# Later query stores, an earlier first sum, and states cleared by POOL

## The edit

In `l0_attention` ACT stores only the first chunk of query parts while the chunks are made; it stores the other seven after the first window's query stacks have landed, ahead of its first window. In `l1_latents` DVE scales the column `gq` itself (the separate block `scale_column` is gone), and POOL clears the three states, one in each of the first three groups; `l1_other_blocks` clears nothing. In `l1_shared` the down projection and the sum of chunk 0 come ahead of the up projection and the hidden rows of chunk 1; the later chunks keep their order.

```diff
--- before.py
+++ after.py
@@ -863,9 +863,8 @@
 
             for g in range(CHUNKS):
                 move_queries(g)
-                if g >= 1:
-                    store_queries(g - 1)
                 if g == 1:
+                    store_queries(0)
                     move_context(0)
                 if g == 2:
                     round_keys(0)
@@ -874,7 +873,10 @@
                 if g == 5:
                     act.wait_ge(sem["rows_set"], ONE + 3)
                     move_values(0, 0)
-            store_queries(CHUNKS - 1)
+
+            act.wait_ge(sem["q_stacked"], ONE + Q_STACK)
+            for g in range(1, CHUNKS):
+                store_queries(g)
             act.wait_ge(sem["state_ready"], ONE + 1)
             each_window(act, live, last, n, window)
             end = act.snap(n)
@@ -1703,7 +1705,7 @@
             each(dve, body)
 
 
-def l1_latents(nc, x_sb, ident, gain, shift, wkv, gk, wq, gq, qbd, klT, vl):
+def l1_latents(nc, x_sb, ident, gain, shift, wkv, gk, wq, gq, qbd, klT, vl, states):
 
 
     GROUPS = NT // GT // 2
@@ -1723,7 +1725,7 @@
         sem = [{n: a.sem(f"l_{n}{h}") for n in (
             "var_ready rstd_ready xn_ready xnT_ps xnT_sb kv_ps sq_sb v_sb ms_ready rms_ready nr_ready nT_ps "
             "nT_sb").split()} for h in HALVES]
-        expo_set, steps = a.sem("l_expo_set"), a.sem("l_steps")
+        expo_set, steps, scaled, cleared = (a.sem("l_" + n) for n in "expo_set steps scaled cleared".split())
         block = st.enter_context(nc.Block())
         tile_of = lambda g, h, i: (g * 2 + h) * GT + i
 
@@ -1749,6 +1751,9 @@
                 if g + 1 < GROUPS:
                     row_roots(g + 1)
                 head_roots(g)
+                if g < len(states):
+                    pool.memset(states[g][0], states[g][1]).then_inc(cleared, 1)
+            pool.wait_ge(cleared, len(states))
 
         @block.tensor
         def _(pe):
@@ -1814,6 +1819,7 @@
                                              scale=gq[of])
                     ins.then_inc(sem[h]["nT_sb"], 1)
             move_rows(0)
+            act.wait_ge(scaled, 1)
             for g in range(GROUPS):
                 square(g)
                 move_values(g)
@@ -1872,6 +1878,7 @@
                                                 ps_kq[c][h][:].rearrange("p t (h d) -> p t h d", d=D1), by_head,
                                                 ALU.mult)
                     ins.then_inc(sem[h]["nr_ready"], 1)
+            dve.tensor_scalar(gq[:], gq[:], SCALE1, None, ALU.mult).then_inc(scaled, 1)
             row_stats(0)
             norm_rows(0)
             for g in range(GROUPS):
@@ -1903,7 +1910,6 @@
         ps_s = a.ps("r_ps_s", [P, W])
         ps_t = a.ps("r_ps_t", [P, KT, P])
         ps_o = a.ps("r_ps_o", [P, QT, H1, D1])
-        filled = a.sem("r_filled")
         sem = {n: a.sem("r_" + n) for n in (
             "loaded q_sb s_ps s_sb neg_ready p_sb t_ps t_sb o_ps merged steps alpha_ready").split()}
         a.start_at_one()
@@ -1976,9 +1982,6 @@
 
         @block.vector
         def _(dve):
-            for i, (state, value) in enumerate(((m_all, NO_MAX), (l_all, 0.0), (acc_all, 0.0))):
-                dve.memset(state[:], value).then_inc(filled, 1)
-            dve.wait_ge(filled, ONE + 3)
             total = dve.alloc_register("r_steps_at")
             dve.reg_mov(total, ONE)
             scores_in = Awaited(dve, sem["s_ps"], "r_s_ps_at")
@@ -2430,23 +2433,29 @@
 
         @block.tensor
         def _(pe):
-            for c in range(CHUNKS + 1):
-                if c < CHUNKS:
-                    for bank, off, free, seen in ((ps_g, 0, g_sb, g_ps), (ps_u, I1, hid_ready, u_ps)):
-                        pe.wait_ge(free, c * 2)
-                        for half in range(2):
-                            pe.matmul(bank[:, half, :], wgu[:, off + half * P:off + (half + 1) * P],
-                                      xlnT[:, c * CH:(c + 1) * CH], start=True, stop=True).then_inc(seen, 1)
-                if c:
-                    d = c - 1
-                    pe.wait_ge(hid_ready, d * 2 + 2)
-                    if d >= 2:
-                        pe.wait_ge(y_added, d - 1)
-                    for t in range(CT):
-                        for half in range(2):
-                            mm = pe.matmul(ps_y[d % 2][:, t, :], hid[:, d % 2, half, t * P:(t + 1) * P], wd[:, half, :],
-                                           start=(half == 0), stop=(half == 1))
-                    mm.then_inc(y_ps, 1)
+            def up(c):
+                for bank, off, free, seen in ((ps_g, 0, g_sb, g_ps), (ps_u, I1, hid_ready, u_ps)):
+                    pe.wait_ge(free, c * 2)
+                    for half in range(2):
+                        pe.matmul(bank[:, half, :], wgu[:, off + half * P:off + (half + 1) * P],
+                                  xlnT[:, c * CH:(c + 1) * CH], start=True, stop=True).then_inc(seen, 1)
+
+            def down(c):
+                pe.wait_ge(hid_ready, c * 2 + 2)
+                if c >= 2:
+                    pe.wait_ge(y_added, c - 1)
+                for t in range(CT):
+                    for half in range(2):
+                        mm = pe.matmul(ps_y[c % 2][:, t, :], hid[:, c % 2, half, t * P:(t + 1) * P], wd[:, half, :],
+                                       start=(half == 0), stop=(half == 1))
+                mm.then_inc(y_ps, 1)
+            up(0)
+            down(0)
+            up(1)
+            for c in range(2, CHUNKS):
+                up(c)
+                down(c - 1)
+            down(CHUNKS - 1)
 
         @block.scalar
         def _(act):
@@ -2458,20 +2467,26 @@
 
         @block.vector
         def _(dve):
-            for c in range(CHUNKS + 1):
-                if c < CHUNKS:
-                    for half in range(2):
-                        dve.wait_ge(g_sb, c * 2 + half + 1)
-                        dve.wait_ge(u_ps, c * 2 + half + 1)
-                        if c >= 2:
-                            dve.wait_ge(y_ps, c - 1)
-                        dve.tensor_tensor(hid[:, c % 2, half, :], act_g[:, half, :], ps_u[:, half, :],
-                                          ALU.mult).then_inc(hid_ready, 1)
-                if c:
-                    of = slice((c - 1) * CT, c * CT)
-                    dve.wait_ge(y_ps, c)
-                    dve.tensor_tensor(sent[:, of, E:2 * E], x_sb[:, of, :], ps_y[(c - 1) % 2][:],
-                                      ALU.add).then_inc(y_added, 1)
+            def hidden(c):
+                for half in range(2):
+                    dve.wait_ge(g_sb, c * 2 + half + 1)
+                    dve.wait_ge(u_ps, c * 2 + half + 1)
+                    if c >= 2:
+                        dve.wait_ge(y_ps, c - 1)
+                    dve.tensor_tensor(hid[:, c % 2, half, :], act_g[:, half, :], ps_u[:, half, :],
+                                      ALU.mult).then_inc(hid_ready, 1)
+
+            def total(c):
+                of = slice(c * CT, (c + 1) * CT)
+                dve.wait_ge(y_ps, c + 1)
+                dve.tensor_tensor(sent[:, of, E:2 * E], x_sb[:, of, :], ps_y[c % 2][:], ALU.add).then_inc(y_added, 1)
+            hidden(0)
+            total(0)
+            hidden(1)
+            for c in range(2, CHUNKS):
+                hidden(c)
+                total(c - 1)
+            total(CHUNKS - 1)
             s = Steps(dve, steps)
             dve.wait_ge(numbered, 1)
             s.mark(dve.tensor_copy(tile_num_f[:], tile_num[:]))
@@ -2662,18 +2677,6 @@
        "L1_xattn_ln_l_b", "L1_xattn_q_gamma", "L1_xattn_k_gamma", "L1_xattn_W_q", "L1_xattn_W_kv", "L1_xattn_W_out",
        "L1_xattn_b_out", "L1_ffn_gate_w", "L1_ffn_shared_gate_w", "L1_ffn_shared_up_w", "L1_ffn_shared_down_w",
        "L1_ffn_routed_gate_w", "L1_ffn_routed_up_w", "L1_ffn_routed_down_w"]
-
-
-def scale_column(nc, column, factor):
-
-    with ExitStack() as st:
-        done = Alloc(nc, st).sem("column_scaled")
-        block = st.enter_context(nc.Block())
-
-        @block.vector
-        def _(dve):
-            dve.tensor_scalar(column, column, factor, None, ALU.mult).then_inc(done, 1)
-            dve.wait_ge(done, 1)
 
 
 def build_program(nc, d, out):
@@ -2779,10 +2782,10 @@
             klT, vl = a.sb("klT", [P, NT * P]), a.sb("vl", [P, NT, E])
             m_all, l_all = a.sb("m_all1", [P, B, PAIRS]), a.sb("l_all1", [P, B, PAIRS])
             acc_all = a.sb("acc_all1", [P, B, QT, H1, D1])
-            scale_column(nc, gq[:], SCALE1)
             l1_project(nc, "c_", ident, ctx_gain, ctx_shift, wkv, gk,
                        context=(d["ctx_1024"], flags, kT_scratch, v_scratch))
-            l1_latents(nc, x_sb, ident, lat_gain, lat_shift, wkv, gk, wq, gq, qbd, klT, vl)
+            l1_latents(nc, x_sb, ident, lat_gain, lat_shift, wkv, gk, wq, gq, qbd, klT, vl,
+                       ((m_all[:], NO_MAX), (l_all[:], 0.0), (acc_all[:], 0.0)))
             probsT = xln[:, 0:PAIRS * TILES1, :]
```

## The program it belongs to

```
x = x + L0_xattn(ctx, ctx, layernorm(x), mask)   # 16 heads of 8, softmax over keys
x = x + L0_ffn(layernorm(x))                     # 16 experts, top 4, gelu
x = x + L1_xattn(ctx, layernorm(x), mask_b)      # 2 heads of 64; keys: context and latents;
                                                 # q, k scaled by their root mean square
x = x + L1_ffn(layernorm(x))                     # shared: silu(x @ gw) * (x @ uw) @ dw
                                                 # routed: 32 experts, argmax, sigmoid score
```

## Where the time went without the edit

| | us |
|---|---|
| time, median of 3 | 1903.3 (1903.0 to 1905.22) |
| profiled execution: time / span | 1906.04 / 1904.4 |
| PE busy | 1621.2 (85%) |
| DVE busy | 1024.6 (54%) |
| ACT busy | 866.9 (46%) |
| POOL busy | 321.2 (17%) |
| granted TensorE clock, mean | 0.928 |

### Its profile

How to read it: one execution, slowest core, us unless ns; L and a number is a source line. 1 busy time by engine, 2 the same in 40 slices (tenths; PEclk the granted TensorE clock), 3 DMA queues, 4 the chain that set the end, 5 groups by cost and what they waited for, 6 DMA issues and landing times. The chain is left out here.

```text
span 1904.4 us, 35796 instructions
## 1 busy us (share of the span) xinstructions
PE 1621.2 (85%) x10907; PEld 1059.6 (56%) x11005; DVE 1024.6 (54%) x3347; ACT 866.9 (46%) x1301; POOL 321.2 (17%) x556
## 2 busy tenths in 40 slices
PE   3369999998999999669999999999764999977597
PEld 2134444444444444356777777777563888864364
DVE  6547667666766766533444434444454565644343
ACT  4236555565555556523444444444252444443132
POOL 2211111111111111102010000000141000011545
PEclk9689999999999999758999999999887999967799
DMA  2434333344433332311101111111001111152322
GB/s 86 95 65 61 49 48 57 58 59 59 58 48 49 57 57 31 90 17 46 51 33 50 37 47 50 39 45 39 13 1 33 51 39 45 37 210 73 108 79 71
DMA packets 91959, 106.62 MB, mean 56 GB/s; under 512 B 11912, under 2 KB 74554, under 8 KB 90742
## 3 DMA queue, kind: packets, MB, share of 16 engines
q1 hardware_dynamic: 80886, 86.35, 21.8%
q10 hardware_dynamic: 7808, 11.54, 1.7%
q0 software_dynamic: 3072, 6.44, 1.0%
HBM read 71.39 MB, written 33.95 MB: 55 GB/s over the span
## 5 line engine op out<-in xcount | busy, mean ns | idle before, releaser
L938 DVE CUSTOM_DVE_ANT_0 masked<-ps_s,mask_bf 128x512 bf16<-128x512 f32 x512 | 344.6, 690 | 151.9 <-PE ps_s L617 69.4
L1451 DVE SCALAR_TENSOR_TENSOR x_sb<-e_ps_y,weight,x_sb 128x128 f32 x512 | 144.3, 344 | 281.6 <-PE e_ps_y L1269 281.6
L1269 PEld LDWEIGHTS e_ps_y<-w,e_hid 128*128 128x128 f32 x2048 | 248.2, 192 | 57.4 <-issue 34.4
L1269 PE MATMUL e_ps_y<-w,e_hid 128*128 128x128 f32 x2048 | 249.3, 275 | 0.0
L1369 ACT ACTIVATE e_hid<-e_ps_h,b 128x512 f32<-128x512 f32 x256 | 173.8, 687 | 165.0 <-PE e_ps_h L1256 159.7
L617 PE MATMUL ps_s<-k_st,q_st 128*128 128x512 bf16 x416 | 160.0, 385 | 70.9 <-DVE m_win L938 42.1
L1256 PE MATMUL e_ps_h<-xlnT,w 128*128 x448 | 210.8, 593 | 0.0
L641 PE MATMUL ps_p<-q_st,k_st 128*128 128x256 bf16 x1048 | 201.1, 274 | 0.0
L830 ACT ACTIVATE probsT<-ps_p 128x1024 f32<-128x1024 f32 x130 | 133.0, 1023 | 89.1 <-PE ps_p L641 88.3
L830 ACT ACTIVATE xln<-ps_p 128x1024 f32<-128x1024 f32 x132 | 135.1, 1024 | 81.9 <-PE ps_p L641 81.1
L641 PEld LDWEIGHTS ps_p<-q_st,k_st 128*128 128x128 bf16 x1048 | 103.0, 98 | 85.3 <-issue 1.3
(11 more groups left out here) (331 smaller groups left out, 2564.8 us busy)
## 6 DMA issues: line engine op xcount, KB each, us to landing
k_st<-k_parts SPq DMA_DIRECT2D x128, 128.0 KB
sorted_x<-e_empty SPq DMA_DIRECT2D x16, 528.0 KB
xln<-sorted_x SPq DMA_DIRECT2D x24, 264.0 KB, 2.9
k_parts<-key_parts SPq DMA_DIRECT2D x16, 384.0 KB
q_st<-q_parts SPq DMA_DIRECT2D x32, 192.0 KB
ctx_sb<-in_ctx SPq DMA_DIRECT2D x17, 256.0 KB, 15.0
e_rows<-in_ctx SPq DMA_DIRECT2D x16, 256.0 KB, 3.1
v_scratch<-e_v_out ACTq DMA_DIRECT2D x16, 256.0 KB, 2.0
```

What stands on the lines that cost most here:

```text
L938: dve.tensor_tensor_reduce(masked[:, j % 2, :], ps_s[j % 2][:], mask_bf[:, j // 4, wi, :], 1.0, NO_MAX, ALU.add, ALU.max, m_win[:, c:c + 1 ...
L1269: mm = pe.matmul(ps_y[e % 2][:, t, :], hid[:, e % 2, half, t * P:(t + 1) * P], w2[:, e, half, :], start=(half == 0), stop=(half == 1))
L1451: dve.scalar_tensor_tensor(x_t, ps_y[e % 2][:, t, :], w_t, x_t, ALU.mult, ALU.add).then_inc(y_added, 1)
```

## Measured

Run time stayed within half a per cent, up by 0.4%.

The changed kernel took 1911.92 us, the median of six executions (1910.75 to 1915.73), the kernel before 1904.19 us beside it (1902.31 to 1905.73). The ratio is 1.004 with a 95% interval of 1.0029 to 1.0051: 7.7 us slower, where 6 us faster was forecast.

The account below looks back on a forecast made before the run. The prediction took no engine to bound the start of the first attention, where PE waits for ACT and DVE. It summed -1 - 6.0 + 1 = -6 us to 1897.3 us, and expected 1897.5 us, 1892 to 1903 in 8 of 10 cases.

Parts of the forecast that it names:

- The moved stores, forecast as -1 us: First attention, start of first window: the later stores give back nearly all they gain, -1 us, between -5 and +5.
- the term for ACT: First window: ACT waits for the stacks, issues seven stores, enters 6 to 8 us later, near 110 us.
- perhaps: First window: ACT perhaps fetches its code among the stores; no size given.
- 7 us of issues: Before the first window: fifth to seventh store wait for first to third, 3.1 us each alone; ACT enters 6 to 8 us later.
- The way to the other side: ACT enters its loop behind 2.7 MB of stores, first window at 122 instead of 113 us: about 1908 us; slower 0.06.
- The gain on the loads, forecast as 4 us: First attention: without seven stores beside the loads, stacks land about 4 us earlier, near 103 us; second window's loads took 21.
- The second attention, forecast as -6 us: Before second attention: one block gone (1.5 us wait, 0.15 us work), clearing moved from DVE to idle POOL (4.5 us): -6.0 us.
- The shared expert, forecast as +1 us: Shared expert: first sum about 2.2 us earlier, all later sums 1 us later, head start lost, end moves +1 us.

## Looking back

### Why the prediction was wrong

**The main cause.** The kernel became 7.7 us slower because ACT, which must take part in every step of a window, now does its first instruction of the first window's loop about 12 us later (122.03 us instead of 110.09). It waits in program order for the first query stacks (105 us), spends 7.0 us on issuing seven stores, and only then jumps into the loop, where it needs another 10.0 us before its first instruction. Before the change this entry lay under the stacks' loads. Two lines of that kernel's trace show when ACT could start:

```profile
59.56 0.48 DVE L921 MEMSET ps_o<- 128x512 f32 x1 [0.18 <-DVE neg_m L919]
...
85.69 2.63 ACTq L780 DMA_DIRECT2D q_parts<-parts  x2
```

ACT had issued its last store at 88.3 us. Its first instruction in the loop copies `ps_o`, which was cleared at 60 us and needs no stacks, so all of the 21.8 us up to 110.09 us were entry. The entry thus took longer beside the loads than the 10 us of the changed kernel, but it had begun early and ended 3.0 us after PE's first score; in the two other kernels that kept the stores in their places and had no added wait it ended 3.3 and 3.1 us after it.

The moved stores alone made the kernel 14 us slower (ratio 1.0075, 1.0052 to 1.0098); the changed kernel with the stores back in place was 7.4 us faster than the kernel before (0.9961); and with the same late stores issued by POOL, which has nothing to do then, the ratio was 1.001 (0.9996 to 1.0023). So the loss comes from who issues them; that the bytes move later costs 2 us, at most 4.4 by that interval.

**The moved stores, forecast as -1 us: this step failed, in the term for ACT.** Alone they cost 14 us. The prediction took the stacks to land at 103 us and ACT to enter 6 to 8 us after them, near 110 us, and put nothing into the sum for the entry itself; it named a code fetch only as a "perhaps". The 7 us of issues came as forecast. What was left out of the sum is the entry into the loop:

| kernel | ACT free to enter, us | ACT's first instruction, us | difference |
|---|---|---|---|
| changed | 112.07 | 122.03 | 10.0 |
| moved stores alone | 111.91 | 122.15 | 10.2 |
| moved stores, no waits between them | 111.51 | 122.09 | 10.6 |
| only a wait for the stacks, no store moved | 103.91 | 113.39 | 9.5 |

In the last row PE's first score stands for the landing of the stacks. It shows the entry without any store near: 7 us slower (1.0037, 1.0021 to 1.0052) from one wait that holds ACT until the stacks are there, with eight packets of instructions as the only traffic in between. The way to the other side that the prediction gave a small chance (slower: 0.06) named 122 us for the start of the window, behind the bytes of the stores, and about 1908 us; 122.03 us for ACT is what came, but the kernel with the wait alone shows an entry of 9.5 us without those bytes, so the reason given was right only in part. The trace before held the hint, "issue" as the cause of 25.49 us of idle time of ACT, with nothing of the data that ACT waited for: the prediction read it as time spent beside the loads and not as a cost that is paid wherever ACT enters.

The Trainium skill says in "Runtime: NRT & Kernel Launch", section "Instruction fetch mechanics", that a taken branch whose target lies outside the current two-page window forces a DMA fetch before execution can continue. By that rule a late entry pays in the open what an early one hides. The traces fit with it, with 9.5 to 10.6 us on ACT for this loop and packets of instructions in that time; that ACT's stall is this fetch is not shown. The page gives no time for it.

**The reason for the 7 us of issues was wrong.** The prediction held that the fifth to seventh store wait for the first to third. Without those waits ACT needed 6.98 us instead of 6.99: issues that follow each other take up to 2.1 us each, where one between two chunks took 0.38.

**The gain on the loads, forecast as 4 us: too large.** The stacks arrived at 105.1 us in the changed kernel and at 104.8, 104.5 and 105.2 in the three others with late stores (alone, without waits between them, issued by POOL), against 107.1, 107.0, 103.9 and 105.2 in the four with stores at their old places (the kernel before, the changed kernel with its stores put back, the wait alone, the shared expert's order alone). (For the first four this is the first late store's issue, for the others PE's first score, both of which waited for the stacks.) The averages are 104.9 and 105.8: 0.9 us, less than the spread between executions. The loads of the first stacks, from 81.23 us on, took 24 us with no store beside them; the 21 us that the prediction took from the second window didn't carry over. Why is open.

**The second attention, forecast as -6 us: right.** Scaling the column without a block of its own gave 1.5 us and the clearing by POOL 4.3 us in the two traces. With the stores back in place the trace shows 2.1 and 4.1 us. The 4 us are firm: from the last square of the latents to the first score reduction it takes 25.3 and 25.5 us in the two kernels with the change, 29.4 to 29.9 in the six without. The 1.5 us are less so: from the last gelu of layer 0 to the first square it takes 22.9 and 22.3 us, against 24.4 to 25.2 in five without the change and 23.1 in the sixth. With the stores back in place the time was 7.4 us less than before (3.8 to 11 us by its interval).

**The shared expert, forecast as +1 us: right in mechanism, too small to be seen in the time.** The first sum comes 2.4 us earlier; PE idles before the first down projection, and counted from the first hidden rows all later sums and the last scatter come 1.0 us later. Alone it measured 1.0002 (0.9988 to 1.0016).

**What stays open.** What fills ACT's 10 us, and why its entry took 21.8 us beside the loads, no run shows. The routed experts' stretch, from the first to the last turned rows, was 76.1 us after and 79.9 before, which gives back 3.8 us in this pair of traces. It goes with the granted TensorE clock in its first 10 us, 0.73 against 0.52 (the rows below, first before, then the changed kernel with its stores back; columns: us, PE, PEld, DVE, ACT, POOL busy, granted clock, DMA share, GB/s):

```profile
1804.00:1814.00 10.00, 8.78 (x17) 3.86 (x16) 1.65 (x4) 1.19 (x2) 0.00 (x0) 0.52 0.28 96
```

```profile
1799.00:1809.00 10.00, 8.61 (x21) 3.52 (x21) 2.54 (x5) 1.79 (x3) 0.00 (x0) 0.73 0.32 108
```

0.52 is little more than the lower level of 1.2 GHz for the whole stretch, 0.73 means that the clock rose to 2.4 GHz about half way. The changed kernel itself has 0.73 there as well. PE had been idle for 19.2 us before the stretch in the kernel before and for 19.4 us in the changed one, so that wait does not tell them apart. But a kernel without the new order of the shared expert (late stores without waits) had 77.0 us and 0.79, and the new order alone 78.1 us and no gain in time, so it isn't shown that the new order shortens this stage. Also, the trace after loses 2.9 us between the first window and the end of layer 0; identical code differs as much between two executions (the kernel with only the shared expert's order was 4.4 us ahead of the kernel before at the first window and 1.7 us ahead at the shared expert), so that is not put down to the change.

### What to carry to other kernels

Idle time before an engine's first instruction that is put down to "issue" at the entry of a loop was here the cost of getting there, and it is hidden only as long as the engine enters early. Don't put a wait, and stores behind it, in program order ahead of a loop on an engine that the loop needs at once; if they must come late, give them to an engine that is idle then (here that took the loss away and gained nothing). And a head start for one chunk is worth nothing where the sums that follow come no faster than they are used.

### What the runs showed of the hardware

The entry into the loop took ACT 9.5 to 10.6 us when it began after the stacks' loads, 9.5 of them with the DMA engines idle but for packets of instructions (eight, 0.07 MB in all). Begun before or during the loads it took 20.4 to 22.7 us with the stores in their old places, and ended 3.0 to 3.3 us after PE's first score in three kernels. Seven stores of 384 KB issued one behind the other took ACT 7 us, whether waits lay between them or not, while POOL issued the same seven in 5.6 us, 0.76 us for one as the median. The arrival of the same stacks varied by 3 us between kernels whose code up to there was the same.
